# Other places for the forget gate's reads, a closing's root and buffer and a scatter's transfers; three segments routed a turn's end earlier

## The chip, the cores and the metric

The kernel runs on one core of a Trainium2 chip. The metric is the device time of one execution in microseconds (us), the median of several runs.

## The reference

128 images of 128 time steps and 64 joints with 3 numbers each go through three convolutions with layer norms between them and a linear layer; 77 text tokens are put behind each. The 205 tokens of an image (64 wide) pass an attention layer with a running maximum (an mLSTM), and then a mixture of 16 experts of which each token takes two.

```python
h = relu(conv1(layernorm(x)))                 # 5x3 taps, 128 channels
h = relu(conv2(layernorm(h)))                 # 5x2
h = relu(conv3(layernorm(h)))                 # 5x2, 256 channels, seen as 128 x 128
h = layernorm(h) @ out_w + out_b              # 128 tokens of 64
h = concatenate([h, txt], axis=1)             # 205 tokens
z = layernorm(h)
q, k, v = z @ Wq + bq, (z @ Wk + bk) / 8, z @ Wv + bv
i, f, o = split(z @ Wg + bg, 3)               # log_i = 10 tanh((i + input_bias)/10)
# log_f = -softplus(f); scan over the tokens: m = max(log_f + m, log_i),
# M = exp(..) M + exp(..) v k^T, n likewise; out = sigmoid(o) * M q / max(|n q|, 1e-6)
h = h + out / rms(out) * norm_scale
z = layernorm(h)
top2, idx = top_k(z @ gate_w + gate_b, 2); g = softmax(top2)
moe = sum_j g_j * (relu(z @ w1[idx_j] + b1[idx_j]) @ w2[idx_j] + b2[idx_j])
h = h + layernorm(z + moe)
```

## The kernel before

**Turns.** The 128 images are 16 groups of 8. Turn t of 22 works on several groups at once: conv1 of group t, conv3 of group t-1, conv2 of group t (in this order on TensorE), the attention of group t-2, and the output and gate logits of group t-3. Convolutions run in fp16 with a high and a low part: TensorE multiplies `act` (high, made by ScalarE in `high`, L1106) and its low part (made by GpSimd in `low`, L1385, as full minus high), so a convolution starts only when both are there. `low(1,t)` is for conv2, `low(0,t+1)` for conv1 of the next turn, `low(3)` (tile `res`) for the output.

**Segments.** Each group's 1640 tokens are one segment, segment g of group g. Its tokens are saved to DRAM (`save`, L567 and L568), its logits read back (`load_segment`, L575, tile `wide`), VectorE picks the two experts (`choose`, L888 to L907), TensorE counts (`count`), VectorE works out each token's row (`assign`, L912 on). GpSimd then scatters the tokens to DRAM sorted by expert: 26 indirect DMAs a segment (L1438, `xs_dram<-rows`). Experts run over 11 slots of 4 tiles a segment, 176 slots in all: a slot is read (`x_tile<-xs_dram`, L637), multiplied by the weights of its experts (4 DMAs `expert<-in_experts`, L559 and L560, on SyncE's queue), and its result stored (`es_dram<-o_tile`, L644). GpSimd gathers two results for every token: 26 indirect DMAs (L1455, `got<-es_dram` or `st<-es_dram`). Last comes the closing of the chunk: `close_first` on VectorE (L957 to L969; it adds to `stream`, loaded by SyncE at L651), the root on ScalarE (`close_root`, L1092 and L1093), `close_last` on VectorE, a store by SyncE (L658).

**What sets the order.** Each engine runs a list in written order. A turn has 12 places m0 to m11 for expert steps on TensorE; one step carries one slot's hidden product, another's second product and a third's result. GpSimd's transfers go into four gaps of a turn: A before `low(1,t)`, B between `low(1,t)` and `low(0,t+1)`, C after that and before `low(3,t-1)`, D after. The function `plan` fills them: `room` says how many transfers a gap takes, a segment may be scattered from the gap in which it is routed (`routed`, group + 4), gathered when all its slots' results are stored. It also says at which place SyncE loads a slot's rows and weights. Weights of the last 33 slots lie in tiles that the convolutions no longer use, and ScalarE's queue carries some of them.

**ScalarE around the forget gate**, in every turn: `high(1,t)`, then `forget` (it reads PSUM twice, L1170 and L1171, after which TensorE may write there, and takes exp and log, L1172 and L1173), the products for i and k, `close_root`, then `turned_copy` (L1218 and L1222), which empties the PSUM tiles of the transposed tokens. In turn 18 alone it also issues `save` and `load_segment`.

## Time and profile before

| | |
|---|---|
| median of 3 runs | 2141.57 us (2139.93 to 2148.96) |
| the profiled execution | 2144.14 us, its span from first to last instruction 2142.3 us |
| TensorE | 1786.1 us busy (83%) |
| VectorE | 1390.6 us (65%) |
| ScalarE | 1226.3 us (57%) |
| GpSimd | 1143.1 us (53%) |
| mean granted TensorE clock | 0.88 of full speed |

The program has two parts: turns 0 to 15, in which the convolutions keep TensorE full, and turns 16 to 21, from about 1646 us, in which only experts, attention and routing of the last groups are left. A row of the timeline gives start, duration, engine, line, out<-in, how many instructions are merged in it, and in brackets how long the engine idled before it and what ended that. "issue" in the brackets means that nothing the profile shows was waited for.

### The profile page before, as it was taken

The numbers are of one execution on the slowest core, as the hardware profiler recorded it, in microseconds if no ns is written. First come the engines' busy times: TensorE is split into PE (matmuls) and PEld (weight loads), VectorE is DVE, ScalarE is ACT, GpSimd is POOL, SyncE is SP. The second block draws the span as 40 slices with busy tenths as digits, with TensorE's granted clock in tenths as the row PEclk, the third lists the DMA queues.
The fourth block names the chain that finished last, engine by engine and source line by source line (L and its number), as shares of the span: only waits on it lengthen the run. The fifth ranks groups of instructions, "written<-read, shape, count | busy, mean of one in ns | idle before, by whom it ended". The sixth has DMA issues, their size and how long they took to land.

```text
span 2142.3 us, 33122 instructions
## 1 busy us (share of the span) xinstructions
PE 1786.1 (83%) x9872; PEld 1048.9 (49%) x9872; DVE 1390.6 (65%) x3080; ACT 1226.3 (57%) x2741; POOL 1143.1 (53%) x1036
## 2 busy tenths in 40 slices
PE   3689889899989999999999999999999876864540
PEld 1234444455555555555555555555555554554440
DVE  3343667746678787778787868686877574644232
ACT  2335574648585767676767667676666555442220
POOL 3110111705565757575757575766666677176534
PEclk9899999979999999999999999999998877665555
DMA  4000010224354535354444454545454555567531
GB/s 163 15 18 18 1 46 1 71 74 133 101 146 106 152 105 154 103 143 120 133 124 133 119 139 111 143 113 142 119 134 115 139 140 141 149 162 194 143 89 27
DMA packets 330963, 234.59 MB, mean 110 GB/s; under 512 B 122848, under 2 KB 315232, under 8 KB 330656
## 3 DMA queue, kind: packets, MB, share of 16 engines
q1 hardware_dynamic: 295352, 199.49, 33.4%
q0 software_dynamic: 26624, 26.93, 5.2%
q10 hardware_dynamic: 8808, 6.05, 1.0%
q8 instruction: 79, 1.29, 0.3%
q14 instruction: 100, 0.82, 0.1%
HBM read 169.67 MB, written 62.66 MB: 108 GB/s over the span
## 4 chain that ended last, share of the span: by engine, by line
POOL 43%; issue 37%; PE 9%; DVE 6%; ACT 2%; DMA 2%; SPq 1%; POOLq 0%; ACTq 0%
POOL xs_dram L1438 18%; POOL got L1455 15%; POOL act L1385 8%; PE conv_bank L1499 2%; PE double L1610 2%; POOL res L1385 2%; PE double L1599 2%; ACT x_room L1099 1%; PE double L1604 1%; DVE stats L747 1%; DMA x_tile<-xs_dram 1%; DVE full L764 0%; PE double L1560 0%; SPq L559 0%; DVE full L765 0%
## 5 line engine op out<-in xcount | busy, mean ns | idle before, releaser
L1499 PE MATMUL conv_bank<-act,w_hi 128*128 128x512 f16 x2400 | 739.0, 390 | 61.7 <-POOL act L1385 45.0
L1438 POOL DMA_INDIRECT xs_dram<-rows,slot x416 | 473.9, 1139 | 134.3 <-issue 125.9
L1455 POOL DMA_INDIRECT got<-es_dram,slot x390 | 408.8, 1048 | 187.0 <-issue 115.5
L1385 POOL TENSOR_TENSOR act<-full,act 128x512 f16<-128x512 f32 x128 | 183.0, 1455 | 602.5 <-ACT act L1106 602.5
L1499 PE MATMUL conv_bank<-act,w_lo 128*128 128x512 f16 x1200 | 466.1, 388 | 0.0
L1499 PEld LDWEIGHTS conv_bank<-act,w_hi 128*128 128x128 f16 x2400 | 235.2, 100 | 359.1 <-issue 93.3
L1499 PEld LDWEIGHTS conv_bank<-act,w_lo 128*128 128x128 f16 x1200 | 119.0, 99 | 152.6 <-issue 12.8
L1599 PE MATMUL double<-xT,expert 64*128 64x128 f32 x1216 | 119.9, 320 | 83.5 <-issue 37.0
L1242 ACT ACTIVATE xT<-double 128x256 f32<-128x256 f32 x176 | 66.4, 377 | 206.8 <-PE double L1610 181.9
L1610 PE MATMUL double<-expert,hid 128*128 128x64 f32 x1216 | 171.6, 289 | 5.7 <-ACT hid L1246 5.7
L1246 ACT ACTIVATE hid<-double,expert 128x128 f32<-128x128 f32 x608 | 172.5, 372 | 4.0 <-issue 4.0
L1610 PEld LDWEIGHTS double<-expert,hid 128*128 128x128 f32 x1216 | 165.5, 211 | 8.2 <-issue 6.5
L1599 PEld LDWEIGHTS double<-xT,expert 64*128 64x128 f32 x1216 | 89.0, 205 | 148.3 <-issue 101.3
L1119 ACT ACTIVATE x_room<-conv_bank,cb 128x512 f32<-128x512 f32 x48 | 33.0, 687 | 210.0 <-PE conv_bank L1499 205.2
L952 DVE TENSOR_TENSOR o_tile<-o_tile,expert 128x256 f32<-128x256 f32 x152 | 72.4, 478 | 121.3 <-ACT o_tile L1251 121.2
L1099 ACT ACTIVATE x_room<-x_room,shift,rstd 128x192 f32<-128x192 f32 x256 | 128.7, 599 | 6.6 <-DVE shift L759 6.6
L747 DVE BATCH_NORM_STATS2 stats<-x_room 128x6 f32<-128x192 f32 x256 | 77.1, 375 | 63.7 <-ACT x_room L1119 54.3
L1604 PE MATMUL double<-ident,x_tile 128*128 128x128 f32 x352 | 87.4, 335 | 31.9 <-DMA x_tile<-xs_dram 31.9
L764 DVE TENSOR_TENSOR full<-x_room,gam 128x1536 f32<-128x1536 f32 x32 | 64.2, 2007 | 66.0 <-ACT x_room L1099 66.0
L1085 ACT ACTIVATE lnv<-var,eps 128x8 f32<-128x8 f32 x64 | 19.3, 301 | 152.8 <-DVE var L753 152.8
L1099 ACT ACTIVATE h<-h,shift,rstd 128x128 f32<-128x128 f32 x256 | 101.8, 492 | 0.2 <-DVE shift L759 0.2
L765 DVE TENSOR_TENSOR full<-full,bet 128x1536 f32<-128x1536 f32 (+1 forms) x64 | 96.2, 1503 | 2.2
(264 smaller groups left out, 3411.6 us busy)
## 6 DMA issues: line engine op xcount, KB each, us to landing
expert<-in_experts SPq DMA_DIRECT2D x598, 128.5 KB
x_tile<-xs_dram SPq DMA_DIRECT2D x176, 128.0 KB
es_dram<-o_tile SPq DMA_DIRECT2D x176, 128.0 KB
x_room<-in_x SPq DMA_DIRECT2D x16, 768.0 KB, 4.5
stream<-tok_dram SPq DMA_DIRECT2D x16, 768.0 KB
tok_dram<-tm SPq DMA_DIRECT2D x15, 576.0 KB
xs_dram<-rows,slot POOLq DMA_INDIRECT x416
got<-es_dram,slot POOLq DMA_INDIRECT x390
```

The source lines that it names most:

```text
L747: last = dve.bn_stats(stats[k][:, b, :], source(k, b))
L765: dve.tensor_tensor(full_of(k), full_of(k), gains(k, bet), ALU.add).then_inc(norm_ready[k], 1)
L952: dve.tensor_tensor(o[:, :, :], o[:, :, :], experts[WHICH[q]][:, :, 192:256], ALU.add).then_inc(expert_result_ready, 1)
L1099: last = act.activation(source(k, b), source(k, b), ACT.Identity, bias=shift[:, k, b:b + 1], scale=rstd[k][:, b:b + 1])
L1246: last = act.activation(hid[hidden % 2][:, n, :], tile[:, n % 2, 128 * (n // 2):128 * (n // 2) + 128], ACT.Relu, bias=experts[WHICH[hidden ...
L1385: last = pool.tensor_tensor(halves(k, 1)[:, w], full_of(k)[:, w], halves(k, 0)[:, w], ALU.subtract)
L1438: pool.indirect_dma_start(xs_dram[s.no % XR], bass.IndirectOffsetOnAxis(ap=slot[0:p, s.no % GR, m, col:col + 1], axis=0), rows[0:p, rows_a ...
L1455: pool.indirect_dma_start(got[BUFFER[c]][0:p, col - first, m, :], None, es_dram[s.no % ER][0:s.slots * QR], bass.IndirectOffsetOnAxis(ap=s ...
L1499: mm = pe.matmul(dst, wt[k][:, o:o + T], src[:, half, w_in, :, kh:kh + J], start=(n == 0), stop=(n == last_n))
L1599: mm = pe.matmul(tile[:, n % 2, at_:at_ + 128], wt[q, n, 0:128], xT[q, at_:at_ + 128], start=True, stop=True)
L1604: mm = pe.transpose(tile[:, 1, 256 + 128 * n:384 + 128 * n], x_tiles[turned_ % XRING][:, 2 * n:2 * n + 2, :].rearrange("p n f -> p (n f)") ...
L1610: mm = pe.matmul(tile[:, 0, 256 + 64 * n:320 + 64 * n], hid[result % 2][:, n, :], experts[WHICH[result]][:, n, 128:192], start=True, stop= ...
```

## The change

- `plan`: gap B takes 26 transfers instead of 20, gap C none instead of 6. A scatter thus lies whole between `low(1,t)` and `low(0,t+1)`.
- Segments 13, 14 and 15 are routed at the end of turns 16, 17 and 18, the turn of their logits (before, only segment 15 was; 13 and 14 in the following turn), and scattered in gap D there. Slots open at place 2 of turns 17, 18 and 19; before, those of segments 13 and 14 opened at place 0 of turns 18 and 19, ten places later, and those of 15 where they do now. The plan has 191 expert steps instead of 195; turns 17 to 20 hold 15, 15, 12 and 4 steps instead of 13, 13, 12 and 12. Their weights are loaded from place 0 of turn 17 on, six places earlier; results are stored at most one place after their step. `choose`, `count`, `assign` take new places on VectorE and TensorE, and ScalarE issues `save` and `load_segment` for groups 13, 14 and 15.
- ScalarE: the two reads of `forget` come before `high(1,t)`, exp and log after it; `turned_copy` comes before `close_root`; `gate_exp` before `log_den`.
- The output of a closing is written to `y_square` and stored from there, so `stream` is loaded for the next chunk once the sum is made, ahead of the rows of place 5 and of the next `x`. VectorE waits for the last store before it overwrites `y_square`. `load_rows` waits for the saved tokens.

GpSimd's list in one of the turns from 4 to 14, from `low(1,t)` to `res` of the output, before:

```order
65 L1385 TENSOR_TENSOR act<-full,act 128x8x64 x3
66 L1438 DMA xs_dram<-rows,slot 5632x64 x20
67 L1385 TENSOR_TENSOR act<-full,act 128x8x64 x3
68 L1438 DMA xs_dram<-rows,slot 5632x64 x6
69 L1385 TENSOR_TENSOR res<-full,res 128x8x64 x2
```

The second `act` row is `low(0,t+1)`, for conv1 of the next turn, behind 20 scatter transfers. The same stretch of GpSimd's list after (lines shifted by 8):

```order
63 L1393 TENSOR_TENSOR act<-full,act 128x8x64 x3
64 L1446 DMA xs_dram<-rows,slot 5632x64 x26
65 L1393 TENSOR_TENSOR act<-full,act 128x8x64 x3
66 L1393 TENSOR_TENSOR res<-full,res 128x8x64 x2
```

It now stands behind 26, and nothing but `res` and `low(3)` follows it.

ScalarE in turn 16, from the last copy of `turned_copy` (L1222) on, before:

```order
1331 L1222 ACTIVATE tm<-double 128x8x16
1332 L1222 ACTIVATE tm<-double 77x8x16
1333 L1242 ACTIVATE xT<-double 128x256
```

The copies are followed by the next expert step. The same place of ScalarE's list after:

```order
1331 L1228 ACTIVATE tm<-double 128x8x16
1332 L1228 ACTIVATE tm<-double 77x8x16
1333 L568 DMA tok_dram<-tm 128x8x144
1334 L569 DMA tok_dram<-tm 77x8x144
1335 L576 DMA wide<-tok_dram 128x12x16
1336 L576 DMA wide<-tok_dram 104x16
1337 L1248 ACTIVATE xT<-double 128x256
```

Four DMA issues, the reads of which wait for the writes, stand ahead of the next expert step's copy; the same stands in turns 17 and 18 (before: in 18 alone).

GpSimd's list from the scatter of segment 12 in turn 16 on, before:

```order
143 L1438 DMA xs_dram<-rows,slot 5632x64 x26
144 L1385 TENSOR_TENSOR res<-full,res 128x8x64 x2
145 L1455 DMA got<-es_dram,slot 128x64 x24
146 L1455 DMA got<-es_dram,slot 104x64 x2
147 L1438 DMA xs_dram<-rows,slot 5632x64 x26
148 L1455 DMA got<-es_dram,slot 128x64 x24
149 L1455 DMA got<-es_dram,slot 104x64 x2
150 L1438 DMA xs_dram<-rows,slot 5632x64 x52
151 L1455 DMA got<-es_dram,slot 128x64 x24
152 L1455 DMA got<-es_dram,slot 104x64 x2
153 L1455 DMA st<-es_dram,slot 128x64 x24
```

Row 147 is segment 13's scatter, row 150 those of 14 and 15. The same stretch after:

```order
132 L1446 DMA xs_dram<-rows,slot 5632x64 x26
133 L1393 TENSOR_TENSOR res<-full,res 128x8x64 x2
134 L1446 DMA xs_dram<-rows,slot 5632x64 x26
135 L1463 DMA got<-es_dram,slot 128x64 x24
136 L1463 DMA got<-es_dram,slot 104x64 x2
137 L1446 DMA xs_dram<-rows,slot 5632x64 x26
138 L1463 DMA got<-es_dram,slot 128x64 x24
139 L1463 DMA got<-es_dram,slot 104x64 x2
140 L1446 DMA xs_dram<-rows,slot 5632x64 x26
141 L1463 DMA got<-es_dram,slot 128x64 x24
142 L1463 DMA got<-es_dram,slot 104x64 x2
```

Segment 13's scatter (row 134) now comes ahead of segment 11's gather, 14's ahead of 12's, and the one of segment 15 still ahead of 13's. The last two gathers (14, 15) follow behind both lists.

```diff
-                room = (26, 20, 6, 0)[gap] if t < NG else 26
+                room = (26, 26, 0, 0)[gap] if t < NG else 26
...
-            weight = after(None, routed * PLACES + (6 if routed < NG + 3 else 0) + q - seg_of_slot[q].slot0)
+            weight = after(None, routed * PLACES + (0 if routed > NG else 6) + q - seg_of_slot[q].slot0)
...
-            moved.setdefault(step_place.get(k + 1, out_place[q] + 1), []).append((k + 1, 1, q))
+            at = min(step_place.get(k + 1, out_place[q] + 1), out_place[q] + 1)
+            moved.setdefault(at, []).append((k + 1 if at == step_place.get(k + 1) else -1, 1, q))
...
-            return [s for s in SEGS if (s.routed == t + 1 == NG + 3 if last else s.routed == t < NG + 3)]
+            return [s for s in SEGS if (s.routed == t + 1 > NG if last else s.routed == t <= NG)]
...
-                if c:
-                    sp.wait_ge(chunk_stored, streamed(c - 1))
+                wait(sp, chunk_done, c)
...
-                if on(t - 3) and t < NG + 2:
+                if on(t - 3) and t < NG:
                     save(sp, t - 3)
...
+                if c_:
+                    dve.wait_ge(chunk_stored, streamed(c_ - 1))
                 c.link(dve.tensor_tensor(square, y, y, ALU.mult))
...
-                dve.tensor_tensor(y, y, stream[:, 0:n, D_:2 * D_], ALU.add).then_inc(chunk_done, 1)
+                dve.tensor_tensor(y_square[:, 0:n], y, stream[:, 0:n, D_:2 * D_], ALU.add).then_inc(chunk_done, 1)
...
                 evict(t, 6)
+                if on(t - 2):
+                    forget_read(t - 2)
                 if on(t):
                     high(1, t, conv_done[2], t * 2)
                 if on(t - 2):
-                    forget(t - 2)
+                    forget_log(t - 2)
...
+                if on(t - 3):
+                    turned_copy(t - 3)
                 if (t, 1) in CLOSE and on(t):
                     close_root(CLOSE[t, 1])
-                if on(t - 3):
-                    turned_copy(t - 3)
-                if t == NG + 2:
-                    save(act, NG - 1)
+                if on(t - 3) and t >= NG:
+                    save(act, t - 3)
                     for s in routed_at(t, True):
                         load_segment(act, s)
```

## Rows read from the trace of the kernel before

**Rows 1.** Stretches: length, busy PE, PEld, DVE, ACT, POOL; clock, DMA share, GB/s.

```profile
421.20:540.10 118.90, 112.39 (x610) 63.75 (x611) 70.02 (x169) 74.64 (x167) 44.24 (x38) 0.89 0.35 98
1095.50:1206.80 111.30, 104.88 (x619) 60.60 (x617) 87.24 (x191) 75.61 (x172) 74.47 (x63) 0.97 0.47 128
1191.40:1198.20 6.80, 6.02 (x25) 3.42 (x26) 6.73 (x10) 6.41 (x19) 4.91 (x3) 0.50 0.36 105
1541.90:1646.50 104.60, 101.83 (x619) 59.34 (x616) 79.71 (x176) 69.52 (x160) 68.50 (x61) 1.00 0.48 128
```

**Rows 2.** Waits and timeline of TensorE in turn 11; last, its first conv1 of turn 12.

```profile
PE double L1534 <- DVE st L832: 2.5, 1, 2.5
...
1158.28 0.71 PE L1599 MATMUL double<-xT,expert 64*128 64x128 f32 x8 [1.58 <-ACT arena L1171]
...
1206.84 0.59 PE L1499 MATMUL conv_bank<-act,w_hi 128*128 128x512 f16 x2
```

**Rows 3.** Timeline of GpSimd, turn 11 (1095.5 to 1206.8).

```profile
1156.64 4.14 POOL L1385 TENSOR_TENSOR act<-full,act 128x512 f16<-128x512 f32 x3 [2.88 <-ACT act L1106]
1160.94 1.02 POOL L1438 DMA_INDIRECT xs_dram<-rows,slot  x1 [0.17 <-issue]
...
1189.97 0.95 POOL L1438 DMA_INDIRECT xs_dram<-rows,slot  x1 [0.30 <-issue]
1193.30 5.94 POOL L1385 TENSOR_TENSOR act<-full,act 128x512 f16<-128x512 f32 x3 [2.37 <-ACT act L1106]
1199.38 0.98 POOL L1438 DMA_INDIRECT xs_dram<-rows,slot  x1 [0.15 <-issue]
...
1206.90 0.99 POOL L1438 DMA_INDIRECT xs_dram<-rows,slot  x1 [0.30 <-issue]
```

**Rows 4.** Timeline of GpSimd, turns 4 and 15.

```profile
416.69 4.49 POOL L1385 TENSOR_TENSOR act<-full,act 128x512 f16<-128x512 f32 x3
...
1603.17 5.74 POOL L1385 TENSOR_TENSOR act<-full,act 128x512 f16<-128x512 f32 x3 [2.89 <-ACT act L1106]
1609.07 1.02 POOL L1438 DMA_INDIRECT xs_dram<-rows,slot  x1 [0.17 <-issue]
...
1644.85 0.99 POOL L1438 DMA_INDIRECT xs_dram<-rows,slot  x1 [0.30 <-issue]
```

**Rows 5.** Timeline: ScalarE around the forget gate and VectorE's stream add, turn 12 and 15.

```profile
1267.89 0.98 ACT L1170 ACTIVATE arena<-double,acol 128x820 f32<-128x820 f32 x1
...
1281.74 0.31 ACT L1092 ACTIVATE y_rstd<-y_var,eps 128x13 f32<-128x13 f32 x1 [2.78 <-DVE y_var L969]
...
1275.10 1.02 DVE L962 TENSOR_TENSOR stream<-stream,got 128x832 f32<-128x832 f32 x1 [5.89 <-DMA stream<-tok_dram]
...
1604.33 1.80 DVE L962 TENSOR_TENSOR stream<-stream,got 128x832 f32<-128x832 f32 x1
```

**Rows 6.** Turns 17 and 18: timeline of SyncE, TensorE, ScalarE; a stretch (`choose`).

```profile
1801.31 3.64 SPq L560 DMA_DIRECT2D full<-in_experts  x4
...
1836.53 0.43 SPq L644 DMA_DIRECT2D es_dram<-o_tile  x1
...
1927.40:1934.10 6.70, 3.55 (x16) 3.20 (x15) 6.18 (x19) 1.80 (x6) 5.17 (x6) 0.50 0.17 53
...
1812.76 1.23 PE L1599 MATMUL double<-xT,expert 64*128 64x128 f32 x8 [3.67 <-DMA expert<-in_experts]
...
1921.36 0.38 ACT L1242 ACTIVATE xT<-double 128x256 f32<-128x256 f32 x1 [7.94 <-issue]
```

**Rows 7.** Timeline of GpSimd from 1943 us on.

```profile
1943.91 1.31 POOL L1438 DMA_INDIRECT xs_dram<-rows,slot  x1 [8.31 <-DMA rows<-tok_dram]
...
1980.18 1.18 POOL L1455 DMA_INDIRECT got<-es_dram,slot  x1 [0.30 <-DMA es_dram<-o_tile]
...
2027.65 0.96 POOL L1455 DMA_INDIRECT st<-es_dram,slot  x1 [14.74 <-DMA es_dram<-o_tile]
...
2090.98 0.95 POOL L1455 DMA_INDIRECT got<-es_dram,slot  x1 [29.74 <-DMA es_dram<-o_tile]
```

More of the change, by code:

```diff
@@ L96, in scatter @@
                     nonlocal room, seg_scatter
-                    while room > 1 and seg_scatter < len(segs) and (segs[seg_scatter].routed - (segs[seg_scatter].routed == NG + 3),
-                                                                    3 if segs[seg_scatter].routed == NG + 3 else 1) <= (t, gap):
+                    while room > 1 and seg_scatter < len(segs) and ((segs[seg_scatter].routed - 1, 3) if segs[seg_scatter].routed > NG
+                                                                    else (segs[seg_scatter].routed, 1)) <= (t, gap):
                         s = segs[seg_scatter]
@@ L620, in load_rows @@
                 z = rows_before(s)
+                sp.wait_ge(tokens_saved, 32 * (s.last + 1))
                 if z:
@@ L657, in store_chunk @@
                 for p, l_, h_ in pieces(s, lo, hi):
-                    sp.dma_start(token_rows(out_rows, s, p, l_, h_), stream[0:p, l_ - lo:h_ - lo, 0:D_]).then_inc(chunk_stored, 16)
+                    sp.dma_start(token_rows(out_rows, s, p, l_, h_), y_square[0:p, l_ - lo:h_ - lo, :]).then_inc(chunk_stored, 16)
             ROWS_AT = {}
@@ L684, in _ @@
                     store_chunk(FINISH[t, 0])
+                if (t, 1) in CLOSE:
+                    load_stream(CLOSE[t, 1])
                 expert_rows(t, 5)
@@ L687, in _ @@
                     load_x(t + 1)
-                if (t, 1) in CLOSE:
-                    load_stream(CLOSE[t, 1])
                 for k in (6, 7):
@@ L699, in _ @@
                 for s in SEGS:
-                    if s.routed - 1 == t and t < NG + 2:
+                    if s.routed - 1 == t and t < NG:
                         load_segment(sp, s)
@@ L1058, in _ @@
                 bias_results(t, 10)
-                for s in routed_at(t, True):
-                    take_offsets(s)
-                    assign(s)
                 if on(t - 2):
@@ L1065, in _ @@
                     weigh(t - 2)
+                for s in routed_at(t, True):
+                    take_offsets(s)
                 if on(t - 1):
                     norm_gains(3, t - 1, norm_lo_ready[1], t + 1 if on(t) else NG)
+                for s in routed_at(t, True):
+                    assign(s)
                 bias_results(t, 11)
@@ L1166, in square_h, with forget_read @@
                 act.activation(A["sq_b"], A["h"], ACT.Square).then_inc(out_squares_ready, 1)
-            def forget(g):
+            def forget_read(g):
                 act.wait_ge(filled["f"], g + 1)
@@ L1171, in forget, with forget_log @@
                 read("f", g, act.activation(halves2("lf"), bank2("f", g), ACT.Abs, bias=acol[:, 4:5]))
+            def forget_log(g):
                 c.link(act.activation(A["lf"], A["lf"], ACT.Exp, scale=-1.0))
@@ L1357, in _ @@
                     relu(2, t, 1)
+                for s in routed_at(t, True):
+                    gate_exp(s)
                 if on(t - 2):
                     log_den(t - 2)
-                for s in routed_at(t, True):
-                    gate_exp(s)
                 evict(t, 11)
```

## The prediction

> **What bounds the kernel now.** I read the stretches by turn first, then TensorE's waits, then GpSimd's timeline around the points at which TensorE waits for it, then the tail. Turn 11 stands for turns 6 to 14 (the three up to 1541.90 take 111.7 us each, counted from 1206.84): TensorE is busy 104.88 of 111.30 us, and no other engine over 88 [rows 1]. TensorE binds there, and loses time in few places: 1.58 us each turn until the second read of the forget gate, 2.5 us until VectorE's `st` [rows 2], and for `turned_copy`. Behind the wait for `st` the granted clock is at half for 6.8 us [rows 1]. Turn 15, the last with convolutions, has no conv1 to prepare; its clock stays at 1.00 and it takes 104.60 us [rows 1]. I take that as what TensorE alone would need in a turn.
>
> GpSimd is not busy all the time, but its list has one point that matters: `low(0,t+1)`, which conv1 of the next turn waits for. In turn 11 it ends at 1193.30 + 5.94 = 1199.24 [rows 3], and conv1 starts at 1206.84 [rows 2]: 7.6 us of slack. In turn 4 it starts with no wait behind its scatter, ends at 421.18 [rows 4], and the next conv1 starts at 421.2 [rows 1]. So this point is near the bound already.
>
> From 1646 us on the order is another: experts at half clock, and a chain through the tokens of group 15, its scatter (from 1943.91), and the gathers of 13, 14 and 15 (1980.18, 2027.65, 2090.98) [rows 7].
>
> **The change, part by part.**
>
> (1) *Six more transfers ahead of low(0,t+1), turns 4 to 14.* In turn 11 six of them take 1199.38 to 1207.89, 8.5 us [rows 3]. Cover was 7.6 us of slack. It is used up, and more comes on top. To find where the next conv1 lands I lay GpSimd's chain out. `low(1)` starts 61.1 us after the turn's first conv1. The forget gate's two reads now stand ahead of `high(1)`: 0.98 us each, 1.8 us together with their overlap [rows 5], so it starts at +62.9. Length of `low(1)`: 4.14 in turn 11 [rows 3], 5.74 in turn 15, where VectorE adds to `stream` at the same time and its add takes 1.80 us [rows 4, 5] against 1.02 alone. In turn 12 that add waited 5.89 us for the stream [rows 5]; with the stream loaded early it meets `low(1)` in every turn. I take 4.9, the middle: +67.8. 26 transfers: turn 15 has them in one piece, 1609.07 to 1645.84, 36.8 us [rows 4]; turn 11's 20 and 6 make 30.0 + 8.5 = 38.5 [rows 3]. I take 37.3: +105.1, and 0.2 of issue. `low(0)` takes 4.49 without company [rows 4], 5.94 in turn 11 [rows 3]; ScalarE's `high(0)` is long made. With 4.6: conv1 at +109.9. Ends of this: 4.1 + 36.8 + 4.1 gives 108.1, 5.7 + 38.5 + 5.9 gives 113.2.
>
> The shared port of VectorE and GpSimd is what I see in the 1.80 against 1.02. The Trainium skill (SBUF — State Buffer, "SBUF: two separate sides") says that it is an exclusive lock, held for a whole instruction, also against a VectorE operation with two SBUF inputs. By that rule `low(1)` would be late by one add of 1.02 us and not by the 1.6 of turn 15, and the turn would be 0.3 us longer than with my middle; no term hangs on it.
>
> (2) *Waits of TensorE that go.* The 1.58 for the read goes, as the reads no longer stand behind `high(1)`. `turned_copy` no longer waits behind `close_root` (2.78 us for `y_var` in turn 12 [rows 5]). TensorE alone would then be done near +104.5, the length of turn 15. But it now waits for `low(0)` at +109.9, so this gain is not collected. It turns into some 5 us of idling ahead of conv1.
>
> (3) *Clock.* A wait of 2.5 us in turn 11 was followed by 6.8 us at half clock [rows 1, 2], which costs 3.4 us of work at full clock. One stretch of that kind was in every turn before and is inside the 111.3; the new idle time is as long as all the old waits together and stands at conv1. As the old stretch before it largely lay in waiting time now, I charge 1.7 to 3.4, take 2.6. Turn length after: 109.9 + 2.6 = 112.5, range 109.8 to 115. Against 111.3 that is +1.2, times nine turns +11. Turn 4 has no slack at all, so its six transfers are paid in full: +8.5. Turn 5 gets them out of its way; it had a clock of 0.89 and 118.90 us [rows 1], 7.6 more than turn 11, as its first slots waited for rows scattered late, and I give it 6 of these back: -6. Turn 15 takes up reads and `stream` as above and loses some gathers' room: +4. Sum of the steady part: **+17**.
>
> (4) *Routing of 13 to 15 at the turn's end.* ScalarE issues save and segment loads at place 8 of turns 16 and 17 and is blocked there: in turn 18 that blocked the next `xT` for 7.94 us [rows 6]. VectorE does `choose`, 6.7 us [rows 6], ahead of the masks of turn 16. I put turn 16 at +13: the 7.9, and 5 of the 6.7. Turn 17 has 15 steps for 13, and 21 slots' weights to load instead of 16, since those of segment 13 are now due before it and not in 18. SyncE's rate is plain: seven slots from 1801.31 to 1836.53, 5.0 us a slot without a gap [rows 6], and TensorE waits for exactly these loads (3.67 us at 1812.76) [rows 6]. Five more slots: +25. Turn 18 has fewer of both behind it and gives back some 6. So the tokens of 15 are there about 33 us later, and the scatter that began at 1943.91 begins at 1977, with 36.3 us of length as before.
>
> What follows it becomes shorter. Before: scatter from 1943.91, gather 13 from 1980.18, 14.74 us of waiting ahead of gather 14, 29.74 ahead of 15 [rows 7], and 51.3 from there to the end of the span (2142.3). After: scatter to 2013, gather 13 to 2046 (32.7), the closing of 13 must be through its sums before `got` is free for 14, which holds it until about 2057 (eleven us is an estimate from its chain of six sums of 1.0 to 1.9 us [rows 5] and `close_root`); gather 14 to 2091, gather 15 at once, since turns 19 and 20 hold 16 steps instead of 24: its results took from 1980 to 2091 before, 111 us, two thirds of that are 74, and 2013 + 74 = 2087; end 2091 + 51.3 = 2142. So the tail's +33 and -33 cancel: **+1**, with ends of -28 (weights come in time, turns 16 and 17 lose only the 7.9) and +20.
>
> (5) *The rest.* `gate_exp` before `log_den`, `y_square` as the buffer, `load_rows` waiting for saved tokens: nothing queued behind them waits in turns 6 to 14, since the store is a turn old. At nothing, up to 0.3 a turn.
>
> **Sum.** 2142.3 + 17 + 1 = 2160 of span. The execution lay 1.8 above its span, and the median 2.6 below that execution: 2160 + 1.8 - 2.6, about **2160 us**. What a measurement of this kernel can tell from no change is some 0.5%, 10.7 us.
>
> **Rivals.**
>
> (A) *low(0) is in time.* If scatter transfers take 36 and `low` 4.1 each, it ends at +107 to 108, the clock hardly falls, and the turn is 108.5: nine times -2.8, with turns 4, 5 and 15 as above gives -19, and 2122. For it: turn 15's 36.8 in one piece. Against: `low(0)` took 5.94 in turn 11 and 26 transfers 38.5 [rows 3]. In the extreme TensorE alone binds, 105 a turn, 2090. 13% in all.
>
> (B) *The tail pays.* Weights of segment 13 come in time because some queue ahead has room, turn 17 isn't bound by SyncE, the scatter of 15 is late by less than 8: -28 in the tail and +17 before, 2132. For it: the wait at 1812.76 is only 3.67 us long. Against: SyncE is without a gap from 1801 to 1836 [rows 6]. 15%.
>
> (C) *Both neutral*: turn at 111.3, tail at zero, turn 4 and 5 cancel: 2145. The new idling takes the place of the old waits one for one. 18%.
>
> (D) *Slower by more*: `low(0)` at 5.9, scatter 38.5, the turn at 115: +33, and the tail +10; 2185. It decides from a turn of 114 us. 12%.
>
> **How the numbers follow.** My forecast, 2147 to 2178 as its own range, has 42%. Faster by over 0.5% (below 2131): A and half of B, 0.21. Within: C, the rest of B, a little of the forecast's low end, 0.26. Slower: the rest of the forecast and D, 0.53. The range from 2116 to 2190 leaves out A's extreme and half of D.
>
> **What would show it.** In turns 6 to 14 the wait ahead of the first conv1 should be named `act` by GpSimd, 3 to 6 us, followed by half clock; the wait for the forget read gone; `low(1)` 1.8 later. In turn 17 SyncE without gaps and TensorE waiting for `expert` over 15 us in sum. The scatter of 15 should start near 1977 + 17 and the waits ahead of gathers 14 and 15 fall from 14.74 and 29.74 to about 11 and under 3. I am wrong if conv1 does not wait for GpSimd (step 1), or if turn 17 ends less than 15 us late against its start (step 4).

## The result

The changed kernel takes **2133.97 us** (median of 13 runs, 2127.24 to 2140.69) against 2148.65 (13 runs, 2137.58 to 2163.58) of the kernel before: ratio **0.9933**, 95% interval 0.9909 to 0.9957. That is a small gain, where 2160 and a loss were forecast; it lies in the range, but on the other side. In the experiments below, one of e11's four runs took 2143.40 us at a mean granted clock of 0.867, 30 us above the other three (2104.16 to 2113.38), and counts as a slow execution, outside its ratio. The profiled execution has a span of 2135.4 us, 6.9 less than the 2142.3 before, and those 6.9 hide two larger numbers:

| us of the span | before | after | difference | forecast |
|---|---|---|---|---|
| first conv1 of turn 4 | 328.6 | 322.8 | -5.8 | -1 |
| turn 4 | 92.6 | 100.2 | +7.6 | +8.5 |
| turn 5 | 118.9 | 109.5 | -9.4 | -6 |
| turns 6 to 14, mean | 111.3 | 109.3 | -2.0 each | +1.2 each |
| turn 15 | 104.6 | 103.0 | -1.6 | +4 |
| end of turn 15 | 1646.5 | 1619.2 | **-27.3** | +17 |
| from there to the end | 495.8 | 516.2 | **+20.4** | +1 |

The first row can't be put down to one part. The runs below put that point anywhere from 322.6 to 328.4. Of the eight kernels that read the forget gate early, seven reach it at 322.6 to 324.7 and e3 at 328.0; the six others reach it at 325.6 to 328.6. So the early reads may have a share in it, but no run isolates it, and some 5 of the 27 us up to turn 16 stay unassigned.

Stretches of the changed kernel: turns 5, 11 and 15, and 7 us at the end of turn 11. Columns as in [rows 1]: length, busy time of TensorE, its weight loads, VectorE, ScalarE, GpSimd, granted clock, DMA share, GB/s.

```profile
423.00:532.50 109.50, 103.84 (x609) 59.13 (x609) 69.87 (x163) 73.99 (x166) 41.74 (x37) 0.97 0.38 106
1080.10:1189.10 109.00, 104.56 (x617) 60.60 (x617) 86.36 (x192) 75.32 (x172) 70.37 (x62) 0.97 0.48 130
1174.00:1181.00 7.00, 7.00 (x31) 3.77 (x32) 6.93 (x13) 5.45 (x16) 5.63 (x5) 0.61 0.56 130
1516.20:1619.30 103.10, 101.82 (x617) 59.34 (x617) 79.58 (x176) 68.86 (x158) 65.17 (x57) 1.00 0.47 126
```

Turn 11 answers to the turn of 111.30 us in [rows 1]. The clock is the same 0.97, with one stretch near half in each; turn 5 has gone from 0.89 to 0.97 and from 118.90 us to 109.50.

GpSimd's timeline in turn 11 after the change, to set beside [rows 3]: `low(1)`, the first and last of 26 transfers, `low(0,12)`.

```profile
1143.17 4.17 POOL L1393 TENSOR_TENSOR act<-full,act 128x512 f16<-128x512 f32 x3 [4.71 <-ACT act L1110]
1147.50 1.82 POOL L1446 DMA_INDIRECT xs_dram<-rows,slot  x1 [0.16 <-issue]
...
1184.87 0.99 POOL L1446 DMA_INDIRECT xs_dram<-rows,slot  x1 [0.30 <-issue]
1185.89 3.17 POOL L1393 TENSOR_TENSOR act<-full,act 128x512 f16<-128x512 f32 x3
```

TensorE's timeline at the same place, its first conv1 of turn 12, and at the first conv1 of turn 5:

```profile
1189.12 0.61 PE L1507 MATMUL conv_bank<-act,w_hi 128*128 128x512 f16 x2 [0.74 <-POOL act L1393]
...
422.98 1.03 PE L1507 MATMUL conv_bank<-act,w_hi 128*128 128x512 f16 x2 [8.62 <-POOL act L1393]
```

So the mechanism forecast is there: conv1 now waits for `low(0)`, 8.62 us in turn 5, 4.5 in turn 6, then 1.6 falling to 0.7 in turn 12 and 0.6 in turn 14. `low(1)` starts at +63.1 (forecast +62.9), the 26 transfers take 38.4 us (37.3), `low(0)` ends at +109.0 (+109.9, without the clock). But `low(0)` took 3.17 us and not the 5.94 of [rows 3]. VectorE's timelines say why. Before, during `low(0)`:

```profile
1193.89 2.64 DVE L821 TENSOR_TENSOR_SCAN arena<-arena 128x820 f32<-128x820 f32 x1
1196.56 1.72 DVE L823 TENSOR_TENSOR arena<-arena 128x820 f32<-128x820 f32 x1
1198.20 1.31 DVE L952 TENSOR_TENSOR o_tile<-o_tile,expert 128x256 f32<-128x256 f32 x1
```

And after, during `low(0)`, VectorE idle from 1183.69 on:

```profile
1189.06 0.43 DVE L953 TENSOR_TENSOR o_tile<-o_tile,expert 128x256 f32<-128x256 f32 x1 [5.37 <-ACT o_tile L1257]
```

Before, the `o_tile` add took 1.31 us beside GpSimd where it takes 0.43 alone; both engines were slowed. The six transfers pushed `low(0)` into a gap of VectorE and made it 2.8 us shorter. The Trainium skill (SBUF — State Buffer, "SBUF: two separate sides") describes the pair of ports as exclusive between VectorE and GpSimd; 5.94 against 3.17 agrees with that in kind.

The tail, GpSimd's timeline of the changed kernel: `res` in turn 17, the scatters of 13, 14 and 15, the gather of 14. Beside [rows 7].

```profile
1739.25 2.26 POOL L1393 TENSOR_TENSOR res<-full,res 128x512 f16<-128x512 f32 x2 [18.06 <-ACT res L1110]
1742.29 0.99 POOL L1446 DMA_INDIRECT xs_dram<-rows,slot  x1 [0.79 <-issue]
...
1870.08 1.00 POOL L1446 DMA_INDIRECT xs_dram<-rows,slot  x1 [58.02 <-DVE slot L937]
...
1961.83 1.01 POOL L1446 DMA_INDIRECT xs_dram<-rows,slot  x1 [22.34 <-DVE slot L937]
...
2048.05 0.95 POOL L1463 DMA_INDIRECT got<-es_dram,slot  x1 [17.03 <-DVE stream L964]
```

Counted from the end of turn 15, segment 15's scatter began at 297.4 before and begins at 342.6 now: 45 us later, where 33 were forecast. From that scatter's start to the end it was 198.4 and is 173.6: 25 less, where 33 were forecast. The gather of 14 waits 17.0 us for the closing of 13, as forecast in kind (11 us), and the gather of 15 follows without a wait (under 3).

TensorE's waits of the changed kernel from 1619.3 to 1733.4 (turn 16 but for its last products) and from 1733.4 to 1868.0 (turn 17, likewise): engine, line, what for, us in total, times, longest.

```profile
PE double L1607 <- issue: 7.0, 1, 7.0
...
PE double L1531 <- DVE tiles_i L914: 4.8, 1, 4.8
```

```profile
PE double L1607 <- DMA expert<-in_experts: 20.1, 4, 9.9
PE double L1607 <- ACT xT L1248: 9.2, 2, 5.5
PE double L1516 <- POOL res L1393: 4.9, 1, 4.9
```

The 7.0 in turn 16 is ScalarE blocked by the segment's loads: its next `xT` stands behind them.

```profile
1705.81 1.72 ACTq L576 DMA_DIRECT2D wide<-tok_dram  x2
1707.66 0.38 ACT L1248 ACTIVATE xT<-double 128x256 f32<-128x256 f32 x1 [7.91 <-issue]
```

The 4.8 is VectorE's part: TensorE needs a PSUM tile from which VectorE has yet to copy the segment's counts (L914). In turn 17 the weights are waited for 20.1 us. The kernel before waited there for weights too, 11.6 us.

### The profile page after: what moved, and what is told of

Same layout as the page of the kernel before. It is cut to its first block, busy times and chain, and to the rows that moved or that the text cites. A ratio compares the mean times of both kernels' runs of the same rounds, so it can differ in the third digit from the quotient of the medians.

```text
span 2135.4 us, 33140 instructions
## 1 busy us (share of the span) xinstructions
PE 1773.0 (83%) x9872; PEld 1042.6 (49%) x9872; DVE 1388.9 (65%) x3080; ACT 1222.3 (57%) x2741; POOL 1122.3 (53%) x1036
## 4 chain that ended last, share of the span: by engine, by line
POOL 41%; issue 36%; PE 9%; DVE 5%; SPq 4%; ACT 3%; DMA 2%; POOLq 0%; ACTq 0%; DVEq 0%
POOL xs_dram L1446 18%; POOL got L1463 13%; POOL act L1393 6%; PE conv_bank L1507 3%; PE double L1618 2%; SPq L560 2%; POOL res L1393 2%; SPq L561 1%; PE double L1607 1%; POOL st L1463 1%; PE double L1531 1%; ACT x_room L1103 1%; PE double L1612 1%; DVE stats L748 1%; DVE full L765 1%
## 5 line engine op out<-in xcount | busy, mean ns | idle before, releaser
L1446 POOL DMA_INDIRECT xs_dram<-rows,slot x416 | 484.5, 1165 | 205.5 <-issue 125.1
L1463 POOL DMA_INDIRECT got<-es_dram,slot x390 | 403.2, 1034 | 134.0 <-issue 116.7
L1393 POOL TENSOR_TENSOR act<-full,act 128x512 f16<-128x512 f32 x128 | 157.0, 1253 | 592.6 <-ACT act L1110 592.3
L1507 PEld LDWEIGHTS conv_bank<-act,w_lo 128*128 128x128 f16 x1200 | 119.5, 100 | 154.3 <-issue 15.9
L1607 PE MATMUL double<-xT,expert 64*128 64x128 f32 x1216 | 118.5, 317 | 50.7 <-DMA expert<-in_experts 23.6
L765 DVE TENSOR_TENSOR full<-x_room,gam 128x1536 f32<-128x1536 f32 x32 | 64.2, 2007 | 66.0 <-ACT x_room L1103 66.0
```

Of the source, the lines that this page charges most:

```text
L765: c.link(dve.tensor_tensor(full_of(k), whole(k), gains(k, gam), ALU.mult))
L1393: last = pool.tensor_tensor(halves(k, 1)[:, w], full_of(k)[:, w], halves(k, 0)[:, w], ALU.subtract)
L1446: pool.indirect_dma_start(xs_dram[s.no % XR], bass.IndirectOffsetOnAxis(ap=slot[0:p, s.no % GR, m, col:col + 1], axis=0), rows[0:p, rows_a ...
L1463: pool.indirect_dma_start(got[BUFFER[c]][0:p, col - first, m, :], None, es_dram[s.no % ER][0:s.slots * QR], bass.IndirectOffsetOnAxis(ap=s ...
L1507: mm = pe.matmul(dst, wt[k][:, o:o + T], src[:, half, w_in, :, kh:kh + J], start=(n == 0), stop=(n == last_n))
L1607: mm = pe.matmul(tile[:, n % 2, at_:at_ + 128], wt[q, n, 0:128], xT[q, at_:at_ + 128], start=True, stop=True)
```

## The experiments

All times are spans of profiled executions where single stretches are compared; ratios are against runs of the kernel before on the same chip. That kernel's median was 2151.72 for e1 to e4, 2141.35 for e5 to e8, 2144.31 for e9 to e11 and 2144.46 for e12, against 2148.65 for the changed kernel; so a difference in span of up to some 10 us between kernels of different sets shows nothing if the ratios do not show it too. The first four undo or do one part each.

**e1: only the scatter's room put back.**

```diff
-room = (26, 26, 0, 0)[gap] if t < NG else 26
+room = (26, 20, 6, 0)[gap] if t < NG else 26
```

> The changed kernel with only the scatter's room back at 20 transfers in gap B and 6 in gap C. Theory now (GpSimd's chain and TensorE's own work are within 1 us of each other at 109.0 us a turn; the six transfers fit because low(0) shrank from 5.9 to 3.2): TensorE no longer waits for low(0) by GpSimd's act, turns 7 to 14 last 107.8 to 108.5 us, turns 5 and 6 get their x_tile waits back (118 and 113 as before), turn 4 is 7 shorter; total within 8 us of the changed kernel. Rival (the scatter's place itself is what shortened the turns, as it takes low(0) out of VectorE's way): turns 7 to 14 go back to 110 to 111.5 us, total 2148 to 2155, near the kernel before.

Measured: span 2121.5, ratio 0.9853 (0.9818 to 0.9889). Turns 7 to 14 last 107.0 or 108.1 to 108.3, mean 107.6, and TensorE's waits in turn 11 are these, with none for GpSimd:

```profile
PE double L1542 <- DVE st L833: 2.5, 1, 2.5
PE double L1607 <- ACT o_tile L1257: 0.6, 1, 0.6
```

Turn 5 is back at 116.5, turn 6 only at 109.5 (113 expected). So in the changed kernel the six transfers cost: 109.0 against 107.6, 1.4 us a turn. Step 1 of the prediction named the right thing, at nearly four times its price (109.9 against 104.5, 5.4 us). The total fell by more than the 8 us expected: 13.9.

**e2: only the scatter's room changed, in the kernel before.** The diff of e1 the other way round.

> The kernel before with only the scatter's room changed to 26 transfers in gap B and none in C. Prediction's step 1 (the six transfers are dearer than the slack of 7.6 us): the first conv1 waits for GpSimd's act in turns 6 to 14, they last 111.5 to 114 us, total 2150 to 2165. Theory now: low(0) becomes 3.2 us long, ends at +107 and TensorE, late by its own waits, does not wait for it; turns 6 to 14 stay at 110 to 111.5 us, turn 4 is 7.5 longer and turn 5 9 shorter; total 2136 to 2145.

Measured: span 2122.4, ratio 0.9900 (0.9865 to 0.9935): the same edit that costs 14 us in one kernel brings 20 in the other. The span is 14 us below what the theory gave. Turns 6 to 14 last 110.0 on average, turn 5 107.7, turn 4 99.3. From turn 4 on `low(0)` is 3.2 to 4.5 us long and is waited for in turns 5 (7.2) and 6 (1.5) only. What it takes away is another wait, TensorE's for an `x_tile`. In turn 5 before:

```profile
PE double L1604 <- DMA x_tile<-xs_dram: 4.2, 1, 4.2
```

and a stretch of the same turn, in the columns above:

```profile
430.30:454.20 23.90, 22.02 (x107) 12.26 (x108) 8.84 (x22) 11.33 (x26) 1.71 (x2) 0.50 0.36 101
```

This wait depends on when the scatter ends. In turns 5 to 15 of four kernels with 6 transfers in gap C (before, e5, e10, e11; 44 turns): the scatter ends at +2.9 us of the turn or earlier, no wait; at +3.8, 0.4 to 0.5; at +4.1, 0.8; at +5.3 or +5.4, 1.9 to 2.4; at +7.5, 4.0 to 4.2. Six transfers in gap C make the turn's first slots late if the turn is short or if VectorE slows `low(0)`. All 26 in gap B can't. In turn 5 that wait was followed by these 24 us at half clock, some 12 us of TensorE's time. In the changed kernel the wait and most of the half clock are gone, and turn 5 gained its 9.4 us.

**e3: only ScalarE's order changed, in the kernel before.**

```diff
                 evict(t, 6)
+                if on(t - 2):
+                    forget_read(t - 2)
                 if on(t):
                     high(1, t, conv_done[2], t * 2)
...
+                if on(t - 3):
+                    turned_copy(t - 3)
                 if (t, 1) in CLOSE and on(t):
                     close_root(CLOSE[t, 1])
```

> The kernel before with only ScalarE's order changed: the forget gate's two reads ahead of high(1), turned_copy ahead of close_root. Theory now (ScalarE's order brings the whole of the steady gain, 2 to 3 us a turn): the waits of 1.58 for the read and of 0.8 to 2.1 for tm are gone, turns 6 to 14 last 107.8 to 109 us, total 2112 to 2122 with the old tail. Rival (its waits only move, to the st wait or to the close_root and the clock): turns 110 to 111.5 us, total 2136 to 2145.

Measured: span 2120.7, ratio 0.9887 (0.9852 to 0.9921). The total is as the theory had it, the turns are not: 110.0 on average for 6 to 14, as the rival said. The two waits are gone, and a new one stands there; TensorE's waits in turn 11:

```profile
PE double L1527 <- ACT o_tile L1253: 3.5, 2, 2.9
PE double L1538 <- DVE st L832: 0.9, 1, 0.9
```

`close_root` waits for VectorE, VectorE for a late stream (5.89 us in [rows 5]), and what stands behind `close_root` on ScalarE is now the copy of an expert's result. 12.1 of the 21.6 us were turn 5, at 106.7: its `x_tile` wait was 2.6 instead of 4.2 and the long half clock did not follow.

**e4: the old routing of segments 13 and 14 in the changed kernel** (conditions on `routed`, their weights from place 6 again, and `save` and `load_segment` back on SyncE for turns 16 and 17).

```diff
-            return [s for s in SEGS if (s.routed == t + 1 > NG if last else s.routed == t <= NG)]
+            return [s for s in SEGS if (s.routed == t + 1 == NG + 3 if last else s.routed == t < NG + 3)]
```

> The changed kernel with segments 13 and 14 routed as before (in the turn after their logits, saves and segment loads on SyncE for groups 13 and 14, weights from place 6, 195 steps). Theory now (the early routing costs about 20 us in turns 16 to 21, as ScalarE is blocked and SyncE's weight loads bind turn 17): turns up to 15 as in the changed kernel (conv1 of turn 15 near 1516), scatter of segment 15 starts near 1917 to 1925, span 2112 to 2120. Rival (the late start of segment 15 is repaid by the shorter rest, routing neutral within 5): span 2130 to 2140.

Measured: span 2111.8, ratio 0.9823 (0.9785 to 0.9862), and segment 15's scatter starts at 1917.8. The early routing costs 23.6 us. Counted from the first conv1 of turn 15 and with the last `total` product of a turn (`den`) as its end, turn 16 ends at 203.5 against 216.0 (+12.5 for the early routing; forecast +13), turn 17 at 309.9 against 347.8 (+25.4 more; forecast +25), segment 15's scatter starts at 399.3 against 445.6 (+8.4 more; forecast -6). Turn 16 from mark to mark, in the changed kernel, in e4 and in e6 (columns as above):

```profile
1615.10:1732.20 117.10, 90.08 (x482) 60.17 (x480) 72.19 (x176) 64.13 (x146) 65.12 (x62) 0.75 0.45 122
1617.40:1722.00 104.60, 85.82 (x478) 56.82 (x476) 63.39 (x151) 64.09 (x145) 64.07 (x61) 0.80 0.47 130
1616.40:1726.40 110.00, 82.47 (x481) 56.41 (x479) 72.06 (x176) 64.27 (x146) 64.94 (x62) 0.81 0.47 129
```

Of the 12.5 us between the first two, 8.2 are more idle time of TensorE and 4.3 are more busy time at a lower granted clock.

**e5: both put back.** The diffs of e1 and e4 together; what is left is ScalarE's order, the early stream and small moves.

> The changed kernel with both the routing of segments 13 and 14 and the scatter's room (20 in gap B, 6 in C) put back, so that of the change only ScalarE's order, the early stream with the output in y_square, and the small moves are left. Theory (the two edits cost 24 and 14 us in different places and add up): turns 7 to 14 last 107.0 to 108.3, span 2095 to 2101, ratio to the kernel before 0.975 to 0.979, the fastest so far. Rival (with the old routing the tail is bound by something that doesn't move with the turns): span 2104 to 2112.

Measured: span 2094.3, ratio 0.9765 (0.9743 to 0.9787). They add: 2135.4 - 13.9 - 23.6 is 2097.9. The small moves (`gate_exp`, the earlier stores, `load_rows`) were in no run by themselves.

**e6: the late weights shared between SyncE and ScalarE from turn 17 on.**

```diff
-            if weight[0] >= (NG + 2) * PLACES + 9:
+            if weight[0] >= (NG + 1) * PLACES:
                 act_weights.setdefault(weight[0], []).append(q)
```

> The changed kernel, but from turn 17 on the weights that are loaded early (slots from 143) are issued half by SyncE and half by ScalarE (two of four DMAs each), where the changed kernel does so from place 9 of turn 18 only. Theory (SyncE's queue binds turn 17 at 5 us a slot): TensorE's waits for expert in turn 17, 20 us in sum, fall below 8, turn 17 gets 10 to 18 shorter, scatter of segment 15 starts 12 to 20 earlier than 1961.8, span 2117 to 2128. Rival (SyncE's queue is late because it waits itself for results and scatters, so that ScalarE's issues only add to ScalarE): span 2133 to 2142.

Measured: span 2117.6, ratio 0.9900 (0.9872 to 0.9927). TensorE's waits in turn 17:

```profile
PE double L1607 <- issue: 11.3, 3, 5.7
PE double L1607 <- DMA expert<-in_experts: 8.1, 1, 8.1
```

Turn 17 went from 131.8 to 121.8 us and the scatter of 15 starts 18.5 earlier. SyncE's queue does bind turn 17, for 10.0 us of its +25.4; the 11.3 us of `issue` stand where ScalarE now issues weights. Turn 16, whose loads the edit doesn't touch, was 7.1 us shorter as well. The rows under e4 show that this part is the clock: TensorE's busy time is 82.47 us instead of 90.08, at 0.81 instead of 0.75, its idle time the same; what set the clock stays open. By the ratios e6 gains some 7 us on the changed kernel (0.9900 against 0.9933, intervals that overlap) and not the 17.8 of the spans.

**e7: saves and segment loads of turns 16 and 17 on SyncE.**

```diff
-                if on(t - 3) and t < NG:
+                if on(t - 3) and t < NG + 2:
                     save(sp, t - 3)
+                for s in SEGS:
+                    if s.routed - 1 == t and NG <= t < NG + 2:
+                        load_segment(sp, s)
...
-                if on(t - 3) and t >= NG:
+                if t == NG + 2:
                     save(act, t - 3)
```

> The changed kernel, but groups 13 and 14 are saved and their segments read back by SyncE behind the rows of place 8 in turns 16 and 17, not by ScalarE. Theory (ScalarE blocked for 7 to 8 us costs turn 16 its +12.5 us): the 7.0 us wait of TensorE near 1708 goes, turn 16 is 4 to 8 us shorter; in turn 17 SyncE, which binds, loses 5 us more, so the span falls by 0 to 6, to 2129 to 2135. Rival (VectorE's choose ahead of the masks costs turn 16, not ScalarE): turn 16 as long as before within 2 us, span 2135 to 2142.

Measured: span 2133.5, ratio 0.9963 (0.9947 to 0.9979). TensorE's waits in turn 16:

```profile
PE double L1534 <- DVE tiles_i L917: 5.1, 1, 5.1
PE double L1595 <- DVE counts L911: 4.8, 1, 4.8
...
PE double L1545 <- DVE st L836: 2.5, 1, 2.5
```

The 7.0 of ScalarE is gone, and turn 16 is 1.6 us shorter. On turn 16 the rival is right: the wait passes to what stands behind VectorE's `choose` (the `counts`, the `st`, the offsets). That `choose` is late because it must have the logits back from DRAM, whichever queue asks for them, is my reading and wasn't measured by itself. The span, 1.9 lower, lies in the theory's range, but the runs show no gain: ratio 0.9963 against the changed kernel's 0.9933.

**e8: ScalarE's order and the scatter together, in the kernel before** (diffs of e3 and e2).

> The kernel before with two parts of the change together: ScalarE's order, and 26 transfers in gap B. Each alone took 20 to 22 us off. Theory (they don't add: both take away the same stall of turn 5 and the same kind of wait, and GpSimd's list then holds the turn at 109): turns 7 to 14 last 108.9 to 110, span 2112 to 2122. Rival (they act on different waits and add): span 2098 to 2106.

Measured: span 2126.4, ratio 0.9920 (0.9891 to 0.9950): with two parts that took 19.9 and 21.6 off alone, only 15.9. Turns 7 to 14 last 109.2 to 111.1, turn 4 101.0. The span is 4 us outside what the theory gave, within what sets of runs differ by. That they do not add is shown; whether the two together are slower than either alone is not, as the three ratios' intervals overlap.

**e9: the forget gate's reads back behind high(1), in the changed kernel.**

```diff
-                if on(t - 2):
-                    forget_read(t - 2)
                 if on(t):
                     high(1, t, conv_done[2], t * 2)
                 if on(t - 2):
+                    forget_read(t - 2)
                     forget_log(t - 2)
```

> The changed kernel with only the forget gate's reads put back behind high(1). Theory (GpSimd's list holds the turn at 109.0; the reads lengthen it by 1.9 and shorten TensorE's own 107.6 by 1.6): low(1) starts at +61.2 again, low(0) ends at +107 to 107.4, TensorE has its wait of 1.6 back and needs 109.1 of its own; turns 7 to 14 last 109.0 to 110, no gain and no loss, span 2135 to 2143. Rival (TensorE's wait for the read is what counts wherever it binds): turns 110.5 to 111, span 2146 to 2152.

Measured: span 2129.1, ratio 0.9942 (0.9924 to 0.9960). Turns 7 to 14 last 108.0 to 109.6, mean 109.1: no loss, as expected; the span is even 6 under the changed kernel's, outside what I gave, but the ratios (0.9942 and 0.9933) show no difference. TensorE's waits from 1079 to 1190, turn 11 and the first conv1 of turn 12:

```profile
PE conv_bank L1506 <- POOL act L1392: 2.0, 1, 2.0
PE double L1606 <- ACT arena L1175: 1.6, 1, 1.6
PE double L1541 <- DVE st L833: 1.1, 1, 1.1
```

The 1.6 for the read is back, and the wait for `st` has gone from 2.5 to 1.1. With the stream early, reading early moves TensorE's idle time from one place to the other. `low(1)` is 5.7 us long here, as it meets VectorE's two adds; in the changed kernel it starts 1.8 later, meets one, and is 4.17.

**e10: the same edit in e5, where GpSimd has slack.**

> The same edit in the kernel with the old routing and the scatter's 20 and 6 (span 2094.3), in which GpSimd has slack. Theory: here the 1.6 us count in full in every turn, with some 0.5 of clock; turns 7 to 14 last 109 to 110.2, span 2108 to 2118. Rival (the wait only moves idle time that the st wait of 2.5 had anyway): turns stay under 108.3, span 2094 to 2100.

Measured: span 2120.1, ratio 0.9912 (0.9881 to 0.9943). The total is 2 us above what the theory gave, and the way to it is another: seven of the turns 6 to 14 last 105.6 to 111.2, most of them *less* than e5's, and two, turns 10 and 11, 119.3 and 116.7. Turns 9 and 10, and 23 us of turn 10 (columns as above):

```profile
863.10:969.90 106.80, 103.58 (x619) 59.79 (x618) 89.65 (x192) 75.64 (x174) 72.06 (x61) 0.98 0.48 132
969.90:1089.30 119.40, 114.23 (x620) 65.07 (x619) 87.70 (x192) 75.83 (x173) 72.58 (x63) 0.89 0.43 119
981.00:1004.00 23.00, 23.00 (x109) 12.19 (x107) 10.95 (x25) 12.54 (x28) 2.70 (x3) 0.51 0.36 100
```

What stood ahead of it, the scatter's last transfer and TensorE's first `x_tile`:

```profile
973.77 1.46 POOL L1445 DMA_INDIRECT xs_dram<-rows,slot  x1 [0.30 <-issue]
...
979.05 0.41 PE L1611 MATMUL double<-ident,x_tile 128*128 128x128 f32 x2 [2.41 <-DMA x_tile<-xs_dram]
```

The scatter ended 5.3 us into the turn, the slot came 2.41 late, and TensorE then worked 23 us without a pause at half clock.

**e11: only the early stream, in the kernel before.**

```diff
-                    sp.dma_start(token_rows(out_rows, s, p, l_, h_), stream[0:p, l_ - lo:h_ - lo, 0:D_]).then_inc(chunk_stored, 16)
+                    sp.dma_start(token_rows(out_rows, s, p, l_, h_), y_square[0:p, l_ - lo:h_ - lo, :]).then_inc(chunk_stored, 16)
...
+                if (t, 1) in CLOSE:
+                    load_stream(CLOSE[t, 1])
                 expert_rows(t, 5)
                 if on(t + 1):
                     load_x(t + 1)
-                if (t, 1) in CLOSE:
-                    load_stream(CLOSE[t, 1])
```

> The kernel before with only the early stream (loaded ahead of place 5's rows once the last sum is made, output written to y_square and stored from there). Theory (the stream is late in close_first, close_root blocks ScalarE ahead of turned_copy, so TensorE waits for tm): the tm waits of 0.8 to 2.1 go, the 1.6 for the read and 1.5 to 2.5 for st stay, turns 7 to 14 last 109.3 to 110.3, span 2128 to 2136. Rival (low(1) meets VectorE's adds and is 1.6 us longer, which eats it): turns 110.5 to 111.5, span 2138 to 2144.

Measured: span 2103.1, ratio 0.9835 (0.9788 to 0.9882), 39 us less than before by the profile and some 35 by the ratio, the largest gain of any single part, and 25 us below what I gave. Turns 8 to 11 last 105.7 to 107.7: the `tm` wait is gone and the one for `st` is 1.1 instead of 2.5. Turn 9 before and in e11 (columns as above), and TensorE's wait for `st` in turn 10 of e11:

```profile
875.60:985.90 110.30, 105.19 (x620) 61.02 (x618) 87.41 (x191) 75.76 (x173) 71.28 (x62) 0.97 0.47 128
...
864.60:970.30 105.70, 101.91 (x620) 59.48 (x618) 88.59 (x191) 75.30 (x172) 71.80 (x61) 1.00 0.49 134
...
PE double L1535 <- DVE st L831: 1.1, 1, 1.1
```

Of the 4.6 us, 3.3 are TensorE's own time, at full clock all through the turn; the waits that went are the smaller part. Turns 5, 6, 7 and 12 have `x_tile` waits of 4.1, 2.0, 1.9 and 2.0 and last 118.9, 109.8, 109.4 and 111.0.

**e12: the kernel of e10 with 22 transfers in gap B and 4 in C.**

```diff
-room = (26, 20, 6, 0)[gap] if t < NG else 26
+room = (26, 22, 4, 0)[gap] if t < NG else 26
```

> The kernel of the tenth run (old routing, early stream, turned_copy ahead of close_root, the forget gate's reads behind high(1)) with 22 transfers in gap B and 4 in C instead of 20 and 6. Theory (in the runs so far the turn's first x_tile is waited for exactly when the scatter ends later than 3 us into the turn: 0.4 us at +3.8, 2.0 at +5.3, 4.1 at +7.5; and after such a wait the clock may stay at half for tens of us, turns of 116 to 119): the scatter now ends near +0.5 to +2.5, no x_tile waits from turn 6 on, turn 5 under 113, turns 6 to 14 last 105.6 to 107.5, low(0) ends by +103 and isn't waited for; span 2070 to 2090, ratio 0.966 to 0.975. Rival (low(0) is caught by VectorE's work and waited for, or the long turns come from something else): turns of 116 or more remain, span 2095 to 2120.

Measured: median **2073.18**, span 2068.4, ratio **0.9675** (0.9650 to 0.9701), the fastest of all. The scatter ends 1.6 us into the turn, only turn 5 has an `x_tile` wait (1.6), turns 6 to 9 last 105.7 and 105.8. The edit is worth 52 us of span in this kernel, 2120.1 to 2068.4. The longest turn is 11 (columns as above):

```profile
842.80:948.50 105.70, 101.90 (x620) 59.42 (x619) 87.95 (x191) 75.61 (x173) 70.65 (x63) 1.00 0.48 134
1055.80:1164.30 108.50, 104.69 (x620) 60.78 (x618) 87.95 (x191) 75.56 (x173) 70.63 (x62) 0.97 0.47 131
```

The two have the same waits, 3.8 us in sum; they differ in the granted clock alone.

## Why the prediction was wrong

Up to turn 16 the kernel got 27 us faster where 17 slower were forecast, and the tail 20 slower where 1 was. The direction was missed by the first.

**Step 1, GpSimd's chain: right in kind, mis-sized.** conv1 waits for `low(0)`, as forecast, and e1 shows that this costs 1.4 us a turn. The end of `low(0)` was put at +109.9 and is at +109.0. Two durations were put too long, `low(0)` with 4.6 (3.17, as it moved out of VectorE's work) and `low(1)` with 4.9 (4.17), and one too short, the transfers with 37.3 (38.4). The two rows taken as `low` without company were not: in turn 4 VectorE's operation L765 ran from 417.18 for 2.00 us beside the 4.49, in turn 11 its product L960 from 1155.85 for 1.88 us beside the start of the 4.14. Beside one add (L964) `low(1)` is now 4.17, 1.00 longer than alone, and beside two, in e9, 5.71.

**Step 3, the clock: the step that failed.** I charged 2.6 us a turn for a new idle of 5 us. The idle is 0.6 to 1.6 us from turn 7 on; the `st` wait and its stretch of half clock stayed where they were, and no other came. Only the long waits at conv1, 8.62 us in turn 5 and 4.50 in turn 6, had half clock around them:

```profile
418.30:428.50 10.20, 5.52 (x14) 1.92 (x15) 0.00 (x0) 0.00 (x0) 6.50 (x7) 0.50 0.35 95
530.90:537.70 6.80, 5.18 (x13) 1.85 (x14) 6.70 (x14) 0.43 (x2) 3.77 (x4) 0.50 0.31 96
```

112.5 became 109.3 as the mean of turns 6 to 14 (111.5 in turn 6, then 109.0): 3.2 us, nine times, is 29 of the 44 us between forecast and measurement up to turn 16. The 5 us of idle came from step 2, which had TensorE alone done at +104.5, the length of turn 15. By e1 it needs 107.6, as it keeps the 2.5 us for `st` and the half clock beside it, which turn 15 does not have; 109.9 against 107.6 would have been 2.3 us of idle.

**Step 2, waits that go.** Read and `turned_copy` went as said. That `st` stays at 2.5 was not seen. With the stream early, it is 2.5 where the reads are early (the changed kernel, e1) and 1.1 where they are late (e9, e11, e12), so there it is the price of the early reads; in the kernel before, with both late, it was 2.5 as well. The early stream, which the prediction has only as meeting `low(1)`, its buffer in step 5 at nothing, is alone worth some 35 to 39 us (e11): without it the reordering of ScalarE brings a new wait in place of the old ones (e3). Nothing in the prediction gave it a gain.

**Turns 4, 5 and 15.** Turn 4 cost 7.6 (8.5 forecast). Turn 5 gave 9.4 (6). The mechanism was named ("rows scattered late") but used for turn 5 only; e2 shows it in turns 6 and 13 too. It is why e2 is faster than the kernel before. Turn 15 was put at +4 and gave 1.6: it has no conv1 to wait for, so the wait for the read is simply gone (103.0 us in the kernels with early reads and early stream, 104.5 in e2, e11 and e12). Rival A has the sign of the result and the wrong reason: `low(0)` is not in time, the slots are.

**Step 4, the tail.** +13 and +25 for turns 16 and 17 were measured as +12.5 and +25.4 (e4), but the sizes fit better than the reasons. In turn 17, taking SyncE's queue off gives 10.0 of the 25.4 (e6); the rest was not taken apart. In turn 16, taking ScalarE's blocking away gives 1.6 us, not 7.9 (e7), and 4.3 of the 12.5 are the clock, which the prediction had at nothing there. "Turn 18 gives back some 6" failed: it cost 8 more, and the rest of the chain gave back 25 and not 33. Together 20 instead of 1, the upper end of my bound.

**Rivals.** B has the nearest time, 2132, by luck: it is 17 slower up to turn 16 and 28 faster in the tail, and both came out with the other sign. C, 2145, has both parts at zero, where -27 and +20 stand. D's turn of 115 did not happen.

## What to carry to other kernels

Two engines that share a port make an operation's duration depend on where it stands; before pricing a move, read what the other engine does at the new place, not the old duration. Work that is moved off one engine's critical point may be what another engine reads first: transfers in gap C cost nothing at conv1 and 0.4 to 4.2 us (and where the clock went with them, 10 to 12 more) at the first expert step; with two such bounds the best split may lie between: 22 and 4 was the fastest in the one kernel in which it was tried. An edit's worth holds only for the neighbours it was measured with: the scatter's move was worth 20 us alone and cost 14 in the changed kernel.

## What the runs showed of the hardware

Two waits of nearly the same length, 2.5 us for `st` and 2.41 for an `x_tile`, were followed by 6.8 us and by 23 us at half clock, in the latter with TensorE busy all of the time. Most `x_tile` waits of 2 us were not followed by the long stretch (turns 6 and 13 of the kernel before, turns 7 and 12 of e11), two in e10 were. The 4.0 to 4.2 us of turn 5 were followed by 23.9 us at half clock in all five kernels that have them (before, e1, e5, e10, e11). What decides it stays open. One such stretch costs 10 to 12 us, as much as a whole part of this change.
